# Splitting the low-part subtraction of S between two engines, and norm statistics from interleaved pairs of tiles

### What does this kernel compute?

```python
h = _layernorm(x) * (1 + ca) + sa
# attention part: first-order recurrence over the tokens, a product with W, and a 5-tap depthwise convolution
s = a * s + (1.0 - a) * xt                      # lax.scan over tokens -> S
x = x + ga * (S @ W.T + b + conv(h) + conv_b)
h = _layernorm(x) * (1 + cb) + sb
# feed-forward part: one of 8 experts, chosen from the last token
hh = gelu(h @ W1[sel] + b1[sel])
x = x + gb * (h + 0.3 * ((hh @ W2[sel] + b2[sel]) @ Wo + bo))
```

### What was edited?

S_lo's second chunk is subtracted on VectorE, between the two halves of `residual1` of the sequence before, and has a semaphore of its own; POOL keeps the first chunk. The statistics of two tiles come from one `bn_stats` over the two tiles interleaved element by element. Its first three output words serve the first tile of the pair and the last three the second, so nothing is aggregated: word 1 is the mean, word 2 is D times the variance. POOL adds D * EPS, negates the mean, takes the power and multiplies; the missing factor sqrt(D) = 16 is put into the modulation scale once, in the setup. bn_stats instructions fall from eight per sequence to four, bn_aggr from eight to none, VectorE's small operations from four to none; POOL's small operations rise from four per sequence to eight.

```diff
+    ROOT_D = 16.0
...
-            def norm(r, stats_ready, used, nm, ve, rstd, nmr, step, ready):
-
-                pool.wait_ge(stats_ready, r + 1)
+            def norm(r, stats_ready, used, st, rstd, nmr, step, ready):
+
+                pool.wait_ge(stats_ready, HB * (r + 1))
                 wait(pool, used, TT * r)
-                nc.gpsimd.tensor_tensor(rstd[:, :], ve[:, :], minus_half[:, :], ALU.pow).then_inc(step, 1)
-                pool.wait_ge(step, r + 1)
-                nc.gpsimd.tensor_tensor(nmr[:, :], nm[:, :], rstd[:, :], ALU.mult).then_inc(ready, 1)
+                nc.gpsimd.tensor_scalar(rstd[:, :], st[:, :, 2], D * EPS, None, ALU.add).then_inc(step, 1)
+                nc.gpsimd.tensor_scalar(nmr[:, :], st[:, :, 1], -1.0, None, ALU.mult)
+                pool.wait_ge(step, 2 * r + 1)
+                nc.gpsimd.tensor_tensor(rstd[:, :], rstd[:, :], minus_half[:, :], ALU.pow).then_inc(step, 1)
+                pool.wait_ge(step, 2 * r + 2)
+                nc.gpsimd.tensor_tensor(nmr[:, :], nmr[:, :], rstd[:, :], ALU.mult).then_inc(ready, 1)
...
-            def s_low(r, c):
+            def s_low0(r):
                 wait(pool, mix_done, DC * r)
-                pool.wait_ge(S_hi_ready, DC * r + c + 1)
-                nc.gpsimd.tensor_tensor(S_lo[:, c], S[:, c], S_hi[:, c].bitcast(f32), ALU.subtract).then_inc(S_lo_ready, 1)
+                pool.wait_ge(S_hi_ready, DC * r + 1)
+                nc.gpsimd.tensor_tensor(S_lo[:, 0], S[:, 0], S_hi[:, 0].bitcast(f32), ALU.subtract).then_inc(S_lo_ready[0], 1)
...
-                    wait(act, S_lo_ready, DC * r)
+                    for q in S_lo_ready:
+                        wait(act, q, r)
                     normalise(r, xn1, rstd1, nmr1, norm1_ready, xn1_ready)
...
+            def pair_stats(st, r, k):
+
+                pair = xr[:, r % NX, k * TPB:(k + 1) * TPB].rearrange("p t d -> p d t")
+                return nc.vector.bn_stats(st[:, k * TPB:(k + 1) * TPB].rearrange("p t s -> p (t s)"), pair)
+
             def stats1(r):
                 dve.wait_ge(x_loaded[r % NX], 16 * (r // NX + 1))
-                for j in range(TT):
-                    nc.vector.bn_stats(st1[:, j], xr[:, r % NX, j]).then_inc(st1_step, 1)
                 wait(dve, norm1_ready, r)
-                dve.wait_ge(st1_step, TT * (r + 1))
-                for j in range(TT):
-                    ins = nc.vector.bn_aggr(mv1[:, j], st1[:, j])
-                ins.then_inc(aggr1, 1)
-                dve.wait_ge(aggr1, r + 1)
-                nc.vector.tensor_scalar_mul(nm1[:, :], mv1[:, :, 0], -1.0)
-                nc.vector.tensor_scalar_add(ve1[:, :], mv1[:, :, 1], EPS).then_inc(stats1_ready, 1)
+                for k in range(HB):
+                    pair_stats(st1, r, k).then_inc(stats1_ready, 1)
...
-                nc.vector.tensor_scalar_add(mods[:, CA:CA + DC], view[:, CA:CA + DC], 1.0).then_inc(s_mods1, 1)
+                nc.vector.tensor_scalar(mods[:, CA:CA + DC], view[:, CA:CA + DC], ROOT_D, ROOT_D, ALU.mult, ALU.add).then_inc(s_mods1, 1)
...
+            def s_low1(r):
+                wait(dve, mix_done, DC * r)
+                dve.wait_ge(S_hi_ready, DC * r + 2)
+                nc.vector.tensor_tensor(S_lo[:, 1], S[:, 1], S_hi[:, 1].bitcast(f32), ALU.subtract).then_inc(S_lo_ready[1], 1)
+
             def residual1(r):
+
                 for k in range(HB):
+                    if k == 1 and row(r + 1):
+                        s_low1(r + 1)
                     ts = slice(k * TPB, (k + 1) * TPB)
                     dve.wait_ge(t2_done, HB * r + k + 1)
                     nc.vector.tensor_tensor(xr[:, r % NX, ts], xr[:, r % NX, ts], TR[k][:, :].rearrange("p (t d) -> p t d", d=D),
                                             ALU.add).then_inc(x1_ready, 1)
+                    if k == 0:
+                        wait(dve, norm2_ready, r)
                     dve.wait_ge(x1_ready, HB * r + k + 1)
-                    for j in range(k * TPB, (k + 1) * TPB):
-                        nc.vector.bn_stats(st2[:, j], xr[:, r % NX, j]).then_inc(st2_step, 1)
-                wait(dve, norm2_ready, r)
-                dve.wait_ge(st2_step, TT * (r + 1))
-                for j in range(TT):
-                    ins = nc.vector.bn_aggr(mv2[:, j], st2[:, j])
-                ins.then_inc(aggr2, 1)
-                dve.wait_ge(aggr2, r + 1)
-                nc.vector.tensor_scalar_mul(nm2[:, :], mv2[:, :, 0], -1.0)
-                nc.vector.tensor_scalar_add(ve2[:, :], mv2[:, :, 1], EPS).then_inc(stats2_ready, 1)
+                    pair_stats(st2, r, k).then_inc(stats2_ready, 1)
...
                     for d in range(DC):
-                        pe.wait_ge(S_lo_ready, DC * r + d + 1)
+                        pe.wait_ge(S_lo_ready[d], r + 1)
                         ins = mm(Y[e][:, :], mix_w[:, 0, d, es], S_lo[:, d], start=False, stop=(d == DC - 1))
```

More of the change, by code:

```diff
@@ L39, in adaln_attention_ffn_kernel @@
     EPS = 1e-5
+    ROOT_D = 16.0
+    assert ROOT_D * ROOT_D == D
     OUT_SCALE = 0.3
@@ L98, in adaln_attention_ffn_kernel @@
         xr = sb("xr", [P, NX, TT, D])
[L99 to L102, removed]
+        st1 = sb("st1", [P, TT, 3])
         rstd1 = sb("rstd1", [P, TT])
         nmr1 = sb("nmr1", [P, TT])
[L105 to L108, removed]
+        st2 = sb("st2", [P, TT, 3])
         rstd2 = sb("rstd2", [P, TT])
@@ L220, in adaln_attention_ffn_kernel @@
         down_loaded = [sem("down_loaded0"), sem("down_loaded1")]
-        st1_step = sem("st1_step")
-        aggr1 = sem("aggr1")
         stats1_ready = sem("stats1_ready")
@@ L230, in adaln_attention_ffn_kernel @@
         S_hi_ready = sem("S_hi_ready")
-        S_lo_ready = sem("S_lo_ready")
+        S_lo_ready = [sem("S_lo_ready0"), sem("S_lo_ready1")]
         mix_done = sem("mix_done")
@@ L237, in adaln_attention_ffn_kernel @@
         x1_ready = sem("x1_ready")
-        st2_step = sem("st2_step")
-        aggr2 = sem("aggr2")
         stats2_ready = sem("stats2_ready")
@@ L436, in norm1 @@
             def norm1(r):
-                norm(r, stats1_ready, xn1_ready, nm1, ve1, rstd1, nmr1, rstd1_step, norm1_ready)
-            def s_low(r, c):
+                norm(r, stats1_ready, xn1_ready, st1, rstd1, nmr1, rstd1_step, norm1_ready)
+            def s_low0(r):
                 wait(pool, mix_done, DC * r)
-                pool.wait_ge(S_hi_ready, DC * r + c + 1)
-                nc.gpsimd.tensor_tensor(S_lo[:, c], S[:, c], S_hi[:, c].bitcast(f32), ALU.subtract).then_inc(S_lo_ready, 1)
+                pool.wait_ge(S_hi_ready, DC * r + 1)
+                nc.gpsimd.tensor_tensor(S_lo[:, 0], S[:, 0], S_hi[:, 0].bitcast(f32), ALU.subtract).then_inc(S_lo_ready[0], 1)
             def slot(i):
                 if row(i + 1):
-                    norm(i + 1, stats2_ready, xn2_ready, nm2, ve2, rstd2, nmr2, rstd2_step, norm2_ready)
+                    norm(i + 1, stats2_ready, xn2_ready, st2, rstd2, nmr2, rstd2_step, norm2_ready)
                 if i == -3:
@@ L478, in slot @@
                 if row(i + 3):
-                    s_low(i + 3, 0)
-                    s_low(i + 3, 1)
+                    s_low0(i + 3)
                 if i == -3:
@@ L718, in mods_setup @@
                 nc.vector.tensor_copy(mods[:, SA:SA + DC], view[:, SA:SA + DC])
-                nc.vector.tensor_scalar_add(mods[:, CA:CA + DC], view[:, CA:CA + DC], 1.0).then_inc(s_mods1, 1)
+                nc.vector.tensor_scalar(mods[:, CA:CA + DC], view[:, CA:CA + DC], ROOT_D, ROOT_D, ALU.mult, ALU.add).then_inc(s_mods1, 1)
                 nc.vector.tensor_copy(mods[:, SB:SB + DC], view[:, SB:SB + DC])
-                nc.vector.tensor_scalar_add(mods[:, CB:CB + DC], view[:, CB:CB + DC], 1.0)
+                nc.vector.tensor_scalar(mods[:, CB:CB + DC], view[:, CB:CB + DC], ROOT_D, ROOT_D, ALU.mult, ALU.add)
                 for q, m in enumerate((GA, GB)):
@@ L826, in slot @@
                     stats1(i + 4)
+                if i == FIRST:
+                    s_low1(0)
                 for e in experts_at(i, "t3"):
```

### What does the profiler show before the change?

How to read it: one execution, slowest core, us unless ns; L and a number is a source line. 1 busy time by engine, 2 the same in 40 slices (tenths; PEclk the granted TensorE clock), 3 DMA queues, 4 the chain that set the end, 5 groups by cost and what they waited for, 6 DMA issues and landing times.

```text
span 707.8 us, 11426 instructions
## 1 busy us (share of the span) xinstructions
PE 657.7 (93%) x3431; PEld 517.2 (73%) x3431; DVE 599.8 (85%) x1350; ACT 567.2 (80%) x979; POOL 466.8 (66%) x432
## 2 busy tenths in 40 slices
PE   5869589999999999999999999999999999999896
PEld 2758367777777778777777777777777777777764
DVE  1778759999999999999999999999999999997621
ACT  3766668888888889988888888889888888887753
POOL 1544556776777776666767777777677777776542
PEclk9989989999999999999999999999999999999998
DMA  7996644555555554454554555545445555544451
GB/s 243 334 298 207 190 143 150 175 179 153 176 162 167 179 160 138 156 151 173 178 176 153 164 163 180 178 132 148 160 161 177 179 155 174 155 143 151 145 158 55
DMA packets 55457, 120.60 MB, mean 170 GB/s; under 512 B 5643, under 2 KB 43364, under 8 KB 46180
## 3 DMA queue, kind: packets, MB, share of 16 engines
q1 hardware_dynamic: 51316, 115.12, 51.7%
q10 hardware_dynamic: 4080, 4.75, 2.3%
HBM read 61.12 MB, written 25.19 MB: 122 GB/s over the span
## 4 chain that ended last, share of the span: by engine, by line
DVE 42%; POOL 25%; PE 15%; issue 8%; ACT 6%; DMA 2%; SPq 0%; POOLq 0%; DVEq 0%; ACTq 0%
DVE Y L754 24%; POOL S_lo L442 9%; POOL g_lo L434 9%; DVE st L704 5%; DVE xr L803 4%; POOL rstd L420 4%; DVE nm L711 3%; PE Y L922 2%; POOL nmr L422 2%; PE Q L905 2%; PE U L938 2%; PE U L940 1%; PE U L939 1%; DVE mv L708 1%; DVE S L781 1%
## 5 line engine op out<-in xcount | busy, mean ns | idle before, releaser
L434 POOL TENSOR_TENSOR g_lo<-g,g_hi 128x512 fp32r<-128x512 f32 x128 | 191.2, 1502 | 162.1 <-ACT g_hi L559 156.5
L754 DVE SCALAR_TENSOR_TENSOR Y<-h,taps,Y 128x512 f32<-128x512 f32 x320 | 222.9, 752 | 13.1 <-PE Y L922 10.6
L512 ACT ACTIVATE S<-xr,nmr,rstd 128x256 f32<-128x256 f32 x128 | 66.6, 592 | 63.9 <-POOL S_lo L442 59.4
L938 PE MATMUL U<-hid_hi,up_w 128*128 128x512 f32 x256 | 107.1, 419 | 7.7 <-DMA up_w<-up_table 7.7
L953 PE MATMUL Q<-g_hi,down_w 128*128 128x512 f32 x256 | 109.7, 429 | 0.2
L552 ACT ACTIVATE g<-U,up_w 128x512 f32<-128x512 f32 x128 | 88.6, 692 | 24.9 <-PE U L940 21.7
L940 PE MATMUL U<-hid_lo,up_w 128*128 128x512 f32 x256 | 101.6, 397 | 0.0
L939 PE MATMUL U<-hid_hi,up_w 128*128 128x512 f32 x256 | 101.5, 397 | 0.0
L954 PE MATMUL Q<-g_hi,down_w 128*128 128x512 f32 x256 | 101.2, 395 | 0.0
L420 POOL TENSOR_TENSOR rstd<-ve,minus_half 128x4 f32<-128x4 f32 x64 | 65.3, 1020 | 30.1 <-DVE ve L712 23.0
L781 DVE TENSOR_TENSOR_SCAN S<-keep,h 128x512 f32<-128x512 f32 x64 | 75.9, 1228 | 10.3 <-ACT h L647 10.3
(11 more groups left out here) (129 smaller groups left out, 1335.7 us busy)
## 6 DMA issues: line engine op xcount, KB each, us to landing
up_w<-up_table SPq DMA_DIRECT2D x32, 1027.0 KB, 6.6
down_w<-down_tab SPq DMA_DIRECT2D x32, 1024.0 KB, 8.6
xr<-in_L_attn_x_dram SPq DMA_DIRECT2D x32, 512.0 KB, 3.6
out_dram<-xr SPq DMA_DIRECT2D x64, 256.0 KB, 2.3
w_raw<-in_L_ffn_W_dram SPq DMA_DIRECT2D x7, 512.0 KB, 5.3
xr<-in_L_ffn_W_dram ACTq DMA_DIRECT2D x6, 512.0 KB, 7.7
up_table<-down_w SPq DMA_DIRECT2D x2, 1024.0 KB, 7.1
up_table<-up_w SPq DMA_DIRECT2D x2, 1024.0 KB, 5.4
```

The lines of the kernel that those rows point to most:

```text
L434: nc.gpsimd.tensor_tensor(g_lo[:, f], g[:, f % 2], g_hi[:, f].bitcast(f32), ALU.subtract).then_inc(g_lo_ready, 1)
L512: nc.scalar.activation(to[:, j], xr[:, r % NX, j], ACT.Identity, bias=nmr[:, j:j + 1], scale=rstd[:, j:j + 1]).then_inc(ready, 1)
L754: ins = nc.vector.scalar_tensor_tensor(out=Y[c][:, :], in0=h[:, c, k:k + T], scalar=taps[:, c, k:k + 1], in1=Y[c][:, :], op0=ALU.mult, op1 ...
L938: mm(U[f % 2][:, :], up_w[:, par, UP + w:UP + w + P], hid_hi[:, par, c], start=(c == 0), stop=False)
```

### What were the times without the change?

| | before |
|---|---|
| time, median of 3 runs (lowest to highest) | 711.05 us (710.99 to 711.21) |
| profiled execution: own time / span | 709.73 us / 707.8 us |
| granted TensorE clock, mean | 0.985 |
| busy: PE / DVE / ACT / POOL | 93% / 85% / 80% / 66% |
| chain that ended last | DVE 42%, POOL 25%, PE 15%, issue 8%, ACT 6% |
| `L754` convolution step on DVE, x320 | 222.9 us, mean 752 ns |
| `L442` S_lo on POOL, x64 | 81.1 us, mean 1288 ns |
| `L420` power for the norms on POOL, x64 | 65.3 us, mean 1020 ns |
| statistics on DVE: `L704` and `L766` bn_stats, x128 each | 44.8 and 48.2 us |
| the other statistics on DVE: `L708`, `L770`, `L711`, `L712`, `L773`, `L774` | 12.3, 12.3, 24.5, 5.0, 11.0, 9.7 us |

### What did the forecast say?

The prediction took TensorE and VectorE to bound a slot nearly together, with TensorE's 0.75 to 0.9 us wait for S_lo setting the gain: 22 to 29 us over 30 slots off 711 us, giving 685 us, range 675 to 697.

### What happened to the run time?

Faster: a run takes 2.3% less time than it did.

The change made the kernel faster: 694.84 us (692.98 to 696.09) against 711.02 us (710.91 to 711.21), a ratio of 0.9768 with a 95% interval of 0.9753 to 0.9783, or 16.2 us. The profiled execution took 696.09 us with a span of 694.1 us.

The account below looks back on a forecast made before the run.

Parts of the forecast that it names:

- What bounded a slot: In a steady slot of 19.38 us, TensorE and VectorE bound nearly together; TensorE's stall was its wait for S_lo.
- VectorE would keep up: On VectorE, the added subtraction of 0.75 us and one paired bn_stats replace 2.88 us of work, saving 1.4 us per slot.
- A paired bn_stats: On VectorE, one interleaved bn_stats takes at most the 0.75 us of the two it replaces.
- the 1.4 us a slot: On VectorE from 397.67 to 400.55 us, 2.88 us of statistics, aggregation and small operations give way to bn_stats and subtraction.
- the aggregation ahead of the scan: On VectorE, its removal is mostly slack, because the scan already waited for h there; no size given.
- the size of TensorE's gain: TensorE's wait for S_lo almost goes: 0.75 to 0.9 us a slot, 22 to 29 us over 30 slots.
- POOL's four extra small operations would not be felt: On POOL, the four extra tiny operations start about 1.2 us earlier and should cost nothing noticeable.
- The start: In the first slots, where preparing the experts sets the pace, the gain is a little less; no size given.

### Why was the prediction right in direction and in its main term, and too large in its gain?

**What bounded a slot: right in part, and not carried through.** It was said that TensorE and VectorE bound a slot nearly together. In fact neither was full in the unchanged kernel, where a slot took 19.38 us: TensorE lost 0.75 us of it waiting for S_lo, and VectorE was idle for 0.7 us in the usual slot, 0.42 us ahead of the convolution and 0.27 us ahead of the scan. What bounded it was a loop through three engines: POOL's low parts of g and of S (g_lo and S_lo), TensorE's product of S with W, VectorE's convolution, residual and norm-1 statistics, and back to POOL's norm. The change shortens that loop in two places, and the main cause of the outcome is that TensorE's lost time fell from 0.75 to 0.18 us a slot, which needed both halves, because two other loops were nearly as long. With the split of the subtraction alone the slot took 19.22 us on average and the kernel 707.46 us against 711.30: VectorE, with the subtraction added, then had no gap at all, and TensorE waited 0.6 us a slot for its gated output instead. With the new statistics alone the slot took 19.38 us and the kernel 709.85: VectorE was idle for some 3 us a slot while TensorE waited for S_lo 27.4 us in all, as before, in a loop through POOL, TensorE and ScalarE's work for the hidden state. With both the slot took 18.83 us and the kernel 694.84 against 711.02. The halves bring 3.8 and 1.5 us alone, and 16.2 together.

**VectorE would keep up: right, for reasons that were partly wrong.** A paired bn_stats was put at no more than two single ones, 0.75 us, and measured 0.71. The aggregation and the small operations went, and VectorE ends with 0.8 us of slack ahead of every scan. But the 1.4 us a slot that VectorE was to save behind the scan came from a slot in which one small operation was held for 1.32 us, and that happened in 4 of its 32 instances; it took 0.16 to 0.17 us in the others. VectorE's busy time fell by 30 us in all, 0.9 us a slot. And the aggregation ahead of the scan was called mostly slack, although it stood in the loop that bounded the unchanged kernel; with the split alone, where VectorE ran without a gap at 19.2 us a slot, that work was part of the limit.

**The step that failed: the size of TensorE's gain.** The wait for S_lo was to be almost gone, worth 0.75 to 0.9 us a slot and 22 to 29 us in all; the forecast of 685 us takes 26 of them, 0.87 us in each of 30 slots. (30 times 0.9 is 27, not 29.) The slot fell by 0.57 us, over 28 intervals 16.0 us. Of the 10 us that were missing, by an estimate from these numbers, some 5.4 are a wait of 0.18 us a slot that stayed, because the subtraction on POOL was assumed to keep its 1.27 us and that on VectorE to take 0.75. They took 1.74 and 1.43 us when they ran side by side. With VectorE's subtraction left out after the first sequence, POOL's took 1.29 us again, the slot 18.63 us and the kernel 689.37 us: the full 0.75 us a slot that was forecast as the low end, 21 us over 28 intervals. Some 3.5 us more are what the forecast had above 0.75 us: the 0.9 us counted the weight load's wait in full, but what delays TensorE is the gap between matmuls. The last 1.1 us are the two slots fewer, 28 and not 30.

That two such subtractions hold each other up is how the Trainium skill has it, in "SBUF — State Buffer", section "Who interferes with whom": a VectorE instruction with both inputs in SBUF contends with a GpSimd instruction that reads SBUF, and the one that comes second is blocked until the other ends. By that rule, the trace agrees: POOL's S_lo issued while VectorE's subtraction ran is 0.45 us longer (1.74 against 1.29), and VectorE's own takes 0.68 us in the start, where POOL is idle, against 1.43 behind POOL's g_lo. Counted from the end of VectorE's subtraction (411.90 us), POOL's 1.29 us would end at 413.19; it ended at 413.05, and spans on POOL are rough.

The slow small operations of VectorE in the unchanged kernel look alike: one took 1.32 us and ended with POOL's subtraction (400.55 and 400.53 us), another took 0.96 us beside POOL's hid_lo, and with the split alone they took 0.16 and 0.17 us in nearly every slot. They have one input, though, and no run isolates why they were slow.

**POOL's four extra small operations would not be felt: right.** With the whole change, from hid_lo's start to the end of S_lo's first chunk, POOL needs 9.6 us, and 9.1 before; the 0.45 us by which S_lo is longer accounts for the difference. With the statistics alone, where a loop through POOL was the limit, the added operations stood in it, in the place of a wait for VectorE and of a slower multiplication: from the start of hid_lo (the low part of the hidden state) to that of g_lo POOL took 4.44 us there and 4.45 in the unchanged kernel.

**The start.** It was said to gain a little less. The profiled run shows the fourth scan 2.9 us later than before, with a lower granted clock in the first 45 us (0.87 against 1.00 between 20 and 45 us) and one new wait of 2.9 us for VectorE's S_lo of the third sequence. That wait was followed by a wait for a transfer which shrank from 7.7 to 4.7 us, so it cost little. By the medians the start accounts for next to nothing, as the slots alone give 16.0 of 16.2 us; the profiled execution, with 696.09 us, was the slowest of the four. How much of the scatter between runs (692.98 to 696.09) is the clock of the start stays open.

### What carries over to other kernels?

When the critical chain runs through several engines and each of them waits only a little, follow it once around and write down every loop that it closes, with its period. If several are nearly as long, a change that shortens one brings almost nothing, and two changes that fail alone can pay together: try such pairs together before either is dropped. Look at several slots and not at one; an operation's minimum, median and maximum over all slots tell whether the slot read is the usual one. When work is moved from GpSimd to VectorE, cost it with both engines reading SBUF at the same time, and look for a place in VectorE's order beside GpSimd's idle time; the price is paid by both.

### What did the runs show that was not expected?

- A two-input subtraction out of SBUF, 128x512: VectorE alone 0.68 us, behind POOL's 1.43 us; POOL alone 1.27 to 1.29 us, behind VectorE's 1.74 us.
- bn_stats over two interleaved tiles, 128x512 read with a stride of one tile: 705 ns on average, against 0.75 us for two single ones in a row. It gives the mean and D times the variance of each tile, with no aggregation.
- A VectorE operation on 128x4 elements took 1.32 us while POOL's subtraction of S ran, and 0.16 us when it didn't; another took 0.96 us beside POOL's subtraction of the hidden state.
- The gains of the two halves were 3.8 and 1.5 us alone, and 16.2 us together.
